# Attention and gated FFN on eight cores: another order of the steps, 42 warm-up products for 46, and the diagonal masks of the first pass ahead of its scores

**Profile.** How to read it: one execution, slowest core, us unless ns; L and a number is a source line. 1 busy time by engine, 2 the same in 40 slices (tenths; PEclk the granted TensorE clock), 3 DMA queues, 4 the chain that set the end, 5 groups by cost and what they waited for, 6 DMA issues and landing times.

```text
span 96.0 us, 2985 instructions; the slowest of 8 cores (95.0 to 96.0 us)
## 1 busy us (share of the span) xinstructions
PE 88.5 (92%) x1150; PEld 50.0 (52%) x1150; DVE 67.5 (70%) x138; ACT 62.5 (65%) x128; POOL 48.8 (51%) x102
## 2 busy tenths in 40 slices
PE   4999799999999998999999999999999998899850
PEld 3678344454649884535534646347455542346640
DVE  4584994626889499999889898999999352001660
ACT  0324349567442578977989779689479989994310
POOL 7704308999999107462673443654631746642000
PEclk9999999999999999999999999999999999999998
DMA  0974001243424412314223231000000003000003
GB/s 9 246 197 123 0 0 27 55 112 83 111 66 104 114 31 57 86 39 109 55 70 79 65 83 29 9 0 3 7 0 3 7 0 113 7 0 0 0 0 109
DMA packets 7581, 5.30 MB, mean 55 GB/s; under 512 B 1552, under 2 KB 7312, under 8 KB 7568
## 3 DMA queue, kind: packets, MB, share of 16 engines
q1 hardware_dynamic: 6048, 4.13, 17.5%
q10 hardware_dynamic: 1520, 0.98, 4.1%
HBM read 1.38 MB, written 0.52 MB: 20 GB/s over the span
## 4 chain that ended last, share of the span: by engine, by line
PE 79%; ACT 10%; DVE 4%; issue 2%; POOL 1%; POOLq 0%
PE ov L823 17%; PE s L792 11%; PE s L701 11%; ACT probs L529 9%; PE s L753 9%; PE ov L831 8%; PE s L721 5%; PE s L708 5%; PE s L686 3%; PE s L692 2%; PE s L733 2%; PE s L761 2%; PE ov L708 2%; PE s L664 2%; PE ov L701 1%
## 5 line engine op out<-in xcount | busy, mean ns | idle before, releaser
L578 DVE TENSOR_REDUCE rowmax<-s 128x2 f32<-128x1024 f32 (+3 forms) x64 | 44.7, 753 | 5.7 <-PE s L761 5.4
L529 ACT ACTIVATE probs<-s 128x512 f32<-128x512 f32 x80 | 41.3, 618 | 6.4 <-PE s L792 6.1
L421 POOL TENSOR_SCALAR_AFFINE_SELECT probs<-probs 128x256 f32<-128x256 f32 (+1 forms) x54 | 23.3, 445 | 22.2 <-ACT probs L529 22.0
L823 PE MATMUL ov<-probs,v_cols 128*32 128x512 f32 (+3 forms) x256 | 22.3, 442 | 0.6 <-POOL probs L421 0.3
L792 PE MATMUL s<-stack 64*64 64x512 bf16 (+3 forms) x256 | 21.0, 304 | 0.5 <-ACT probs L529 0.3
L753 PE MATMUL s<-stack 64*64 64x320 bf16 (+7 forms) x256 | 16.2, 291 | 0.2
L792 PEld LDWEIGHTS s<-stack 64*64 64x64 bf16 x256 | 8.5, 106 | 9.8 <-ACT probs L529 5.1
L753 PEld LDWEIGHTS s<-stack 64*64 64x64 bf16 x256 | 7.0, 105 | 9.0 <-DVE rowmax L578 4.8
L761 PE MATMUL s<-diag,ident_b 64*64 64x128 bf16 (+1 forms) x160 | 10.4, 206 | 0.0
L823 PEld LDWEIGHTS ov<-probs,v_cols 128*32 128x32 f32 x256 | 5.8, 108 | 7.4 <-issue 5.9
L831 PE MATMUL ov<-ident 128*128 128x256 bf16 x46 | 7.7, 351 | 1.4 <-POOL ident L369 1.4
(11 more groups left out here) (94 smaller groups left out, 93.4 us busy)
## 6 DMA issues: line engine op xcount, KB each, us to landing
stack<-parts SPq DMA_DIRECT2D x48, 64.0 KB, 2.0
x_nat<-in_x SPq DMA_DIRECT2D x1, 256.0 KB, 6.5
stack<-mT_sb SPq DMA_DIRECT2D x16, 4.0 KB
y<-y_sb SPq DMA_DIRECT2D x1, 256.0 KB, 2.3
wg_int<-in_wg ACTq DMA_DIRECT2D x1, 192.0 KB, 4.2
wu_int<-in_wu ACTq DMA_DIRECT2D x1, 192.0 KB, 5.3
wd_int<-in_wd ACTq DMA_DIRECT2D x1, 192.0 KB, 6.3
x_nat<-in_x SPq DMA_DIRECT2D x1, 128.0 KB, 2.8
```

What stands on the lines that cost most here:

```text
L421: nc.gpsimd.affine_select(out=part, in_=part, compare_op=ALU.is_ge, fill=0.0, base=0, pattern=[[0, part.shape[1]], [1, 128]], channel_mult ...
L529: nc.scalar.activation(probs[n % 2][:, i, :], bank[BANK["key", m]], ACT.Exp, scale=float(E) ** -0.5).then_inc(exp_done, 1)
L578: last = nc.vector.tensor_reduce(rowmax[:, n % 2, :, group], s1[m % 2][:, :, col:col + width], AXIS_X, ALU.max)
L823: last = mm(ov[32 * c:32 * c + 32, q0:q1], v_cols[b][:, j, f, sub, c, :], probs[n % 2][:, 2 * r + side, col:col + q1 - q0], start=sub == 0 ...
```

**Old kernel.**

| what | value |
|---|---|
| time, median of 3 runs | 98.04 us (lowest 98.01) |
| the profiled execution: its own time / its span | 97.69 us / 96.0 us |
| spans of the 8 cores | 95.0 to 96.0 us |
| PE, DVE, ACT, POOL busy, share of the span | 92%, 70%, 65%, 51% |
| DVE rowmax, 64 reductions | 44.7 us |
| ACT probs, 80 exponentials | 41.3 us |
| chain that ended last | PE 79%, ACT 10%, DVE 4% |

**Reference program.**

```python
# x: (16, 512, 128); 16 heads of 8; hidden width 384; integer FFN weights times 1/127
xn = layernorm(x)
q, k, v = (einsum('bld,dhe->blhe', xn, w) for w in (Wq, Wk, Wv))
a = einsum('bqhd,bkhd->bhqk', q, k) / 8 ** 0.5
a = softmax(where(tril(ones(L, L)), a, NEG_INF))          # causal
s = einsum('blhe,hed->bld', einsum('bhqk,bkhd->bqhd', a, v), Wout)
g = silu(((silu(xn @ wg.T) * (xn @ wu.T)) @ wd.T))        # per token
out = x + s * g
```

**Modification.** The order text is new. In it q and k of batch 0 are made before gate and most of up (q0, up0.0, k0, v0 after the transposes); the copy of the first half of xT stands ahead of the scaling of the gate and up weights; eleven `row` tiles stand ahead of the first `key`, for ten, and `down2` stands behind the first two units instead of before them; `down0` and `down1` are tagged `!s` (ScalarE applies Silu to them directly; without the tag ScalarE makes a tanh and VectorE multiplies); the step `tab`, which runs a small exponential on ScalarE, moves from ahead of `down1` to far behind the first units; and five `at` steps stand between the last two units. The warm-up has 42 products. In the first pass the masks of a tile, which opened no bank and came last, now come first and open it, and the scores add to it. Where a `key` is tagged `!h` (three of them), one side of the next `row` tile is issued between or behind the products of that unit, on the other rows of the array. A tag `j`, two units made together, is in the code, and no step has it.

```diff
@@ -36,7 +35,7 @@
 
 ROOT_K, ROOT_A, ROOT_B = 0.6127942105392479, -2.0433118260677015, 1.8766131094701306
 ON = SL * (E + 1)
-WARM_UP = 46
+WARM_UP = 42
 RING = 3
 
 
@@ -65,16 +64,16 @@
 
 
 ORDER_TEXT = """
-norm0 gu hat0 vset0 xT0.0@o xT0.1@a0 up0.0@b1 hi0.0 norm1 q0@b0 hi0.1 hat1 mid0.0!p gate0.0@a0 res0.0 vset1
-k0@b1 res0.1 late gate0.1 up0.1@o mid0.1 xT1.0@a0 gate0.2 xT1.1@o up0.2@b0 hi1.0 lo0.0 up1.0 q1@a1 gate1.0@b1
-k1@o lo0.1 res1.0 v0 wd row mid1.0!p row zero0 hi1.1 up1.1 row zero1 v1 gate1.1 lo1.0!p row row gate1.2 res1.1
-up1.2 row row lo1.1!p down0 mx row tab down1 row mid1.1 row down2@o key row key key row key mx key key row key
-key row key key at row key key row key row at at mx key key row key at key key row row key key at key row key
-key at mx row key key key at row key at ev row key key on row key key row at key key key row at mx at key row
-key key row key at at row key key key row at row key key at at mx key ev!v key row key row key!m key on key key
-row at row row key!m key oT at mx row key!m key row key at at key row key key at key key wide key out@a0 key
-key!m at at mx key key!m key key!m at key key ev!v key at key!m key key!m at key key!m at key key!m at key!m key
-key at at at on ev at ev on@b1 on@a1 oT oT@b0 out@b1 out
+xT0.0@a1 gu norm0 hat0 vset0 xT0.1@b0 q0@a0 hi0.0 norm1 up0.0@b0 res0.0 k0@b1 hi0.1 v0 gate0.0 mid0.0 late
+gate0.1@o xT1.0@b1 mid0.1 wd hi1.0 res0.1 vset1 hat1 lo0.0 xT1.1@a0 zero0 zero1 gate0.2@b0 up0.1 q1@b1 gate1.0
+lo0.1 up0.2 gate1.1@a1 res1.0 k1@o row row up1.0 up1.1 mid1.0!p row hi1.1 row gate1.2 v1 row row up1.2 lo1.0!p
+mx!v mid1.1 res1.1 row row down0!s lo1.1 row row down1!s row key key row down2@o mx row key key key row key!h
+row key key at key!h row key row key key mx at key row row key key at at key key row at key key key!h row
+row key key at key key row at mx at ev key row key on row key key at row row key key key at at mx key
+row key key row key at key row key at key key row row key key key at key key row mx at at row ev key
+key on row key key row at mx key key row row key key tab oT row key key!m at key key row wide key
+out@a1 key key key at at key key key mx!v key!m key key at key key key at at key at key key key
+key!m ev!v key key at at key key!m key at at at at at key on@a0 ev at ev on@b1 on oT oT@b1 out@a0 out@b1
 """
 
 
...
-HATS_BEFORE, KEYS_BEFORE = before("hat"), before("key")
+HATS_BEFORE, ROWS_BEFORE = before("hat"), before("row")
+
+SIDE_BESIDE = {ROWS_BEFORE[name]: 1 - name[1] % 2 for name, _ in ORDER if name[0] == "key" and "h" in READER.get(name, "")}
-    return READER.get(("key", UNITS * n + 2 * r + 1)) == "m"
+    return "m" in READER.get(("key", UNITS * n + 2 * r + 1), "")
+assert not any(name[0] == "key" and name[1] % 2 and "j" in tag for name, tag in READER.items())
+assert not any("h" in READER.get(("key", m), "") and "j" in READER.get(("key", m - m % 2), "") for m in range(UNITS * N_Q))
+assert len(SIDE_BESIDE) == sum("h" in tag for name, tag in READER.items() if name[0] == "key")
...
@@ -734,72 +738,99 @@
                                   start=True, stop=True)
                     last.then_inc(full[kind], 1)
 
-            def pass1(n, t):
+            def begin_tile(n, t):
                 b, g = divmod(n, QUARTERS)
-                m = N_T * n + t
-                if m == 0:
+                if n == 0 and t == 0:
                     pe.wait_ge(identb_ready, 1)
                     pe.wait_ge(diag_ready, 2)
                 if t == 0:
                     pe.wait_ge(stack_in[b][g], 16 * len(PAIRS))
-                await_free(("row", m))
+                await_free(("row", N_T * n + t))
+
+            def mask(n, t, side):
                 groups, chunks = TILES[t]
-                cols = [0, *itertools.accumulate(G * (group + 1) for group in groups)]
-
-                def scores(k, side):
-                    rows = slice(G * side, G * side + G)
-                    for d in range(2):
-                        slot = 2 * g + d
-                        mm(s1[m % 2][G * d:G * d + G, side, cols[k]:cols[k + 1]],
-                           stack[b][rows, 2 * slot, G * groups[k]:G * groups[k] + G],
-                           stack[b][rows, 2 * slot + 1, 0:G * (groups[k] + 1)], start=k == 0, stop=False, skip_group_check=True)
-
-                def mask(side):
-                    rows = slice(G * side, G * side + G)
-                    for d in range(2):
-                        at = s1[m % 2][G * d:G * d + G, side, :].rearrange("p (n c) -> p n c", c=G)[:, chunks, :]
-                        last = mm(at, ident_b[rows, rows], diag[rows, 0:len(groups), :], start=False, stop=True,
-                                  skip_group_check=True)
-                    return last
-
-
-                sides = (1, 0) if KEYS_BEFORE["row", m] % 2 else (0, 1)
-                if READER.get(("row", m)) == "w":
-                    for side in sides:
-                        for k in range(len(groups)):
-                            scores(k, side)
-                        last = mask(side)
+                rows = slice(G * side, G * side + G)
+                for d in range(2):
+                    at = s1[(N_T * n + t) % 2][G * d:G * d + G, side, :].rearrange("p (n c) -> p n c", c=G)[:, chunks, :]
+                    mm(at, ident_b[rows, rows], diag[rows, 0:len(groups), :], start=True, stop=False, skip_group_check=True)
+
+            def scores(n, t, k, side):
+                b, g = divmod(n, QUARTERS)
+                groups = TILES[t][0]
+                rows = slice(G * side, G * side + G)
+                col, width = sum(G * (group + 1) for group in groups[:k]), G * (groups[k] + 1)
+                for d in range(2):
+                    slot = 2 * g + d
+                    last = mm(s1[(N_T * n + t) % 2][G * d:G * d + G, side, col:col + width],
+                              stack[b][rows, 2 * slot, G * groups[k]:G * groups[k] + G],
+                              stack[b][rows, 2 * slot + 1, 0:width], start=False, stop=True, skip_group_check=True)
+                return last
+
+            def one_side(n, t, side):
+                mask(n, t, side)
+                for k in range(len(TILES[t][0])):
+                    last = scores(n, t, k, side)
+                return last
+
+            def pass1(n, t):
+                m = N_T * n + t
+                if m in SIDE_BESIDE:
+                    last = one_side(n, t, 1 - SIDE_BESIDE[m])
                 else:
-                    for k in range(len(groups)):
-                        for side in sides:
-                            scores(k, side)
-                    for side in sides:
-                        last = mask(side)
+                    begin_tile(n, t)
+                    for side in range(2):
+                        mask(n, t, side)
+                    for k in range(len(TILES[t][0])):
+                        for side in range(2):
+                            last = scores(n, t, k, side)
                 last.then_inc(s1_full, 1)
+
+            def products(n, i, entry):
+
+                r, side = divmod(i, 2)
+                b, g = divmod(n, QUARTERS)
+                d, j, col = entry
+                slot = 2 * g + d
+                dst = bank[BANK["key", UNITS * n + i]]
+                rows = slice(G * side, G * side + G)
+                alone = not masked_by_pe(n, r)
+                for h in range(2):
+                    last = mm(dst[G * h:G * h + G, col:col + L - 128 * j],
+                              stack[b][rows, 2 * slot + 1, 128 * j + G * h:128 * j + G * h + G],
+                              stack[b][rows, 2 * slot, 128 * j:L], start=alone or col == 0, stop=alone, skip_group_check=True)
+                return last
+
+            def mask_unit(n, i):
+                r, side = divmod(i, 2)
+                dst = bank[BANK["key", UNITS * n + i]]
+                rows = slice(G * side, G * side + G)
+                pe.wait_ge(late_ready, 3)
+                for d, j, col in PASS2[r]:
+                    for h in range(2):
+                        last = mm(dst[G * h:G * h + G, col:col + G * h + G], ident_b[rows, rows], late[rows, G - G * h:2 * G],
+                                  start=False, stop=True, skip_group_check=True)
+                return last
 
             def pass2(n, i):
                 r, side = divmod(i, 2)
-                b, g = divmod(n, QUARTERS)
                 m = UNITS * n + i
+                if side == 1 and "j" in READER.get(("key", m - 1), ""):
+                    return
                 if i == 0:
                     pe.wait_ge(m_in[n % 2], 32 * (n // 2 + 1))
-                await_free(("key", m))
-                dst = bank[BANK["key", m]]
-                rows = slice(G * side, G * side + G)
-                for d, j, col in PASS2[r]:
-                    slot = 2 * g + d
-                    for h in range(2):
-                        last = mm(dst[G * h:G * h + G, col:col + L - 128 * j],
```

(22 more changed lines are left out.)

**After the run.** Slower: a run takes 3.0% more time than it did.

The changed kernel takes 100.94 us (median, 100.67 to 108.22) beside 98.03 us for the kernel before: ratio 1.0295, 95% interval 1.0269 to 1.0321. It is slower. (One execution of each kernel, 108.22 and 107.51 us, was disturbed; the ratio leaves them out.) The profiled execution took 100.95 us and its cores span 97.3 to 99.2 us, for 95.0 to 96.0 us before.

The account below looks back on a forecast made before the run. The prediction took TensorE to bound the kernel nearly everywhere, with VectorE close behind. Its terms, 0.67 + 0.6 - 0.3, gave about 1 us saved: 97.0 us, range 95.4 to 98.4.

Parts of the forecast that it names:

- the last unit of the second pass: End of the kernel: five products with v before it, then exponential, mask, product in a row; 0.3 us lost, table load included.
- the load of ScalarE's table: Now right at the first unit: a 1.28 us load, counted within 0.3 us lost together with the last unit.
- bringing q and k forward: Start: splits and spreading DMAs come some 1.5 us earlier, but TensorE reached the first row tile without idling; counted as nothing.
- four warm-up products fewer: TensorE's warm-up: four products of 0.168 us each removed from the path, 0.67 us, nearly all of it counting.
- better overlap: One-sided tiles beside units: can save a few tenths; part of the 0.6 us gain.
- exponentials that start earlier: First units ahead of down2: up to half a microsecond gained at the end; part of the 0.6 us gain.
- Silu on ScalarE: down0 and down1: takes two multiplications off VectorE where it is not tightest; nothing, or a few tenths.
- the masks in front: Masks put first in their tiles: removes no product; no gain counted.
- The strongest way to a slower kernel: Middle: VectorE or ScalarE starved; three 0.7 us gaps plus table load make 100.3 us; slower had chance 0.05.

**Why the prediction was wrong.**

The forecast was 97.0 us, 1 us faster; measured were 100.94 us, 2.9 us slower (ratio 1.0295, interval 1.0269 to 1.0321).

**The main cause** is the end, and it gives about half of the loss: the new order puts the last unit of the second pass behind five steps of products with v. ScalarE, which in the kernel before ran its last 17 exponentials without a gap, stands idle 1.10 us ahead of the last one, and TensorE then waits 0.69 us for the bank that this exponential reads. Moving that one unit ahead of the five steps took the ratio from 1.0295 to 1.0152. In a kernel whose start had been mended it took 1.14 us (100.15 to 99.01). The forecast named this step but allowed only 0.3 us for it and the load of ScalarE's table together, "as other work fills most of it"; there is no other work left at the end. That is the term that was mis-sized most: 1.1 to 1.4 us for 0.3.

With this wait goes a fall of the clock. In the three kernels with the unit behind the five steps (the changed one and two with another start), 6 of the 12 undisturbed executions had one or two cores at a mean granted clock near 0.96, as it fell from 2.4 to 1.2 GHz for the last stretch; in the four kernels with the unit ahead of them none of 20 did. In the profiled execution the stretch from the last product with v to the end took 8.03 and 8.08 us on the two cores where it fell early, and 7.01 to 7.12 us on the other six. That the idle time brings the fall on is what the count suggests; no run changed the idle time alone, and the kernel before, which has no such wait, also had one core at 0.956 in one of the 18 executions taken beside the experiments.

**The second cause** is the start. The forecast said that TensorE reaches the first row tile without idling, so that bringing q and k forward counts for nothing either way, and that four warm-up products fewer give nearly all of their 0.67 us. In the median core the first transposes were done only 0.4 us earlier (8.87 us for 9.26); on five cores they now wait in part for the normalised tiles. And nothing of it arrived: TensorE stood idle for 0.3 to 1.2 us in front of the first row tile, which began at 22.31 us in the median core, for 21.67.

The DMA that this tile waits for was issued no earlier (19.07 us in the median core, 19.04 before). The first parts of q and k were out 1.3 us earlier, but the second parts, split on ScalarE among copies of v and gates, were not (their DMA was issued at 16.55 us, for 16.48), and from there SyncE takes 2.5 us for the next four issues in both kernels. And it landed later, after 2.7 to 3.5 us for 2.05, since an 8 KB packet of instructions now ran while it was in flight. Six small memsets on VectorE, ahead of everything, moved that packet from 20 to 14 us: the landing was back at 2.02 to 2.07 us on every core, and the ratio fell from 1.0295 to 1.0207 (1.0156 to 1.0259). In the kernel with the last unit early, where no clock fell, the memsets gave 0.52 us (99.53 to 99.01).

By the Trainium skill, "Runtime: NRT & Kernel Launch", section "Instruction fetch mechanics", each engine's sequencer fetches its next block by a DMA queue of its own, and the cost is mostly hidden. The trace shows such packets on two queues, 8 and 14, but the cost was not hidden here: the transfer beside the packet landed 0.6 to 1.5 us late.

**The middle.** The forecast gave 0.6 us for better overlap and for exponentials that start earlier. The first exponential ended later (37.79 for 37.07 us, median), and with both mends in place (the unit early, the six memsets) at 37.58 us, the third at 39.5 us for 38.05. From the third exponential to the last the mended kernel takes 48.1 us, for 48.7 before. But from the first to the last it takes 50.0 us, for 49.7: the new order has the products of down2 behind the first two units, so work was moved across the place where the count starts. A gain of the middle is not shown.

About 0.7 to 1.0 us stays above the kernel before, and its cause was not shown by a run. It is not the late table load, tested together with Silu on ScalarE (both put back as before: 99.06 us, first exponential 0.7 us earlier, third not), and not the masks in front (put back behind: 99.19 us), against 99.01 us with the two mends alone. The trace puts it in two waits of TensorE that the kernel before does not have. The first is 0.53 to 0.55 us on seven cores, for GpSimd's split of the first maxima, as their transpose stands ahead of the 24 products of down0 and no longer behind them. The second is 0.30 to 0.85 us on five cores, for the DMA of these maxima, which SyncE issues 2.0 to 2.6 us after they are copied: it is still busy with the spread of batch 0, whose issues were held up by instruction packets (by 1.5 and 0.6 us on core 0). That was read, not tried.

The table load was in the forecast as a risk and costs nothing that can be seen. By the Trainium skill, "ScalarE: Activation LUTs", section "What ACT_TABLE_LOAD costs", a switch of tables takes about 1.28 us for the load and about 1.38 us for a drain. The trace agrees with the load (1.28 us) and shows no such drain: the load starts 0.02 us behind the function before it, and the exponential 0.01 us behind the load.

**Right** were: that the masks in front remove no product and give nothing that can be seen, and that Silu on ScalarE for down0 and down1 gives nothing to speak of. The strongest way to a slower kernel, gaps in an order that no longer feeds an engine, was right in kind, and its time of 100.3 us was near, by luck: three gaps of 0.7 us and the load of 1.28 us on top of 97.0 us make 100.4, the load cost nothing, and the gaps were at the two ends and not in the middle, where they were looked for. A slower kernel had been given one chance in twenty.

**What to carry to other kernels.**

Where TensorE is busy throughout, a new order is judged at its ends: what the last unit of each chain still has behind it (here exponential, mask, product), and who reads the bank that the next step needs. "It does not wait there" in the old trace is a fact of the old order with a slack that must be read off before something is moved: the DMA landed some 0.6 us before the tile that needed it. And when a DMA lands late for no reason in the program, look at the instruction packets among the DMA records, and shift them by a few instructions of the engine they belong to before the order is blamed. Where a span of time is compared between two orders, check that no work was moved across its ends.

**What the runs showed of the hardware.**

A packet of instructions in flight makes a transfer beside it land late: with an 8 KB packet of queue 14 (taking 0.56 to 1.60 us) inside it, a DMA of 64 KB landed after 2.7 to 3.5 us on eight cores of eight, and after 2.8 to 3.6 us on eight of eight in the kernel with the last unit early, where the packet fell in the same place; with the packet at 14 us, it landed after 2.02 to 2.07 us on eight of eight. The longest packets (1.37 and 1.60 us) went with the longest landings (3.5 and 3.4 us). The packet follows the program of its engine: six instructions more on VectorE brought it 6 us forward. 16 KB packets of queue 8 do the same (1.82 us, landing 3.62 us on the one core where it fell there).

Such a packet also holds up the issuing engine. In the eight profiled executions, with eight cores each, none of the 2334 issues of the spread that SyncE made with no instruction packet in flight took over 0.71 us; all 304 that took over 0.8 us, up to 2.37 us, had one in flight.

A mend at one place can be nearly invisible in the median core and still count in the time: the first row tile came 0.8 us earlier, the median span moved by 0.1 us, and the time went from a ratio of 1.0295 to 1.0207.
